# All attention values behind the second projection, the heads' high parts one projection sooner, another order of splits

### What is the reference?

```python
# x: (8, 64, 2048), all float32; w_q (2048, 4096), w_k and w_v (2048, 1024), w_o (4096, 2048)
x = x + cross_attention(layernorm(x), ctx)
h = layernorm(x)
q = (h @ w_q).reshape(B, S, 8, 4, 128)
k = (h @ w_k).reshape(B, S, 8, 128)
v = (h @ w_v).reshape(B, S, 8, 128)
scores = einsum("bqhgd,bkhd->bhgqk", q, k) * 128 ** -0.5
probs = softmax(where(causal, scores, -inf))
attn = einsum("bhgqk,bkhd->bqhgd", probs, v).reshape(B, S, 4096)
x = x + attn @ w_o
x = x + feed_forward(layernorm(x))
```

### Which lines change?

It has three parts, all for the turns of the loop. The multiplies of values and probabilities, which stood half behind the second and half behind the third projection, all stand behind the second; the second half writes banks 2 and 3, those of the scores, and no longer waits for the copies of the first half. ScalarE copies both halves behind its copy of q0, and makes the high parts of the heads (`heads_high`) behind its copy of v, not behind that of q1. The pieces of the weight are split in the order 0, 1, 2, 3, 6, 4, 5 in place of 0, 1, 2, 6, 3, 4, 5.

```diff
--- before.py
+++ after.py
@@ -767,7 +767,7 @@
 ROWS_OF = [0, 0, 1, 1, 1, 1, 0]
 COLS_OF = [0, 0, 1, 0, 0, 1, 1]
 FROM_RAW = {0: (0, 0), 1: (0, 1), 6: (1, 1)}
-SPLIT_ORDER = [0, 1, 2, 6, 3, 4, 5]
+SPLIT_ORDER = [0, 1, 2, 3, 6, 4, 5]
 PLACE_OF = [0, 1, 2, 0, 1, 2, 3]
 HELD_BY = [(0, 3), (0, 4), (0, 5), (1, 0), (1, 1), (1, 2), (0, 6)]
 
@@ -874,6 +874,7 @@
     ps_s = ps[:, 2:4, :].rearrange("p b (u q) -> p (b u) q", q=LQ)
     ps_p = ps[:, 4:6, :].rearrange("p b (u q) -> p (b u) q", q=P)
     ps_o = ps[:, 6:8, :]
+    ps_s_banks = ps[:, 2:4, :]
     ps_t = ps[:, 2:5, :]
     ps_r = ps[:, 5:8, :]
     ps_wq = ps[:, 2, :]
@@ -1034,7 +1035,7 @@
         return t[:, :, :, b2, :]
 
     def o_ps(b2):
-        return ps_o[:, b2, :].rearrange("p (r h q) -> p r h q", r=2, h=HG)
+        return ps[:, 6 + b2, :].rearrange("p (r h q) -> p r h q", r=2, h=HG)
 
     def strip(h):
 
@@ -1290,7 +1291,7 @@
         def heads_copy(g, half):
             for b2 in range(2):
                 act.wait_ge(pv_done, 4 * (g - 1) + 2 * half + b2 + 1)
-                act.activation(o_fresh(half, b2), o_ps(b2), ACT.Copy).then_inc(o_copied, 1)
+                act.activation(o_fresh(half, b2), o_ps(b2 - 4 * half), ACT.Copy).then_inc(o_copied, 1)
 
         def heads_high(g):
             act.wait_ge(o_sums, 4 * g)
@@ -1310,12 +1311,13 @@
                 act.activation(dst, ps_mm[:, n % 2, :].rearrange("p (b q) -> p b q", q=LQ), ACT.Copy).then_inc(proj_out, 1)
                 if n_wo and what == "k":
                     probs_t(g)
-                if n_wo and what == "q0":
-                    heads_copy(g, 0) if by_parts else heads_out(g, 0)
-                if n_wo and what == "v":
-                    heads_copy(g, 1) if by_parts else heads_out(g, 1)
-                if by_parts and what == "q1":
+                if by_parts and what == "q0":
+                    heads_copy(g, 0)
+                    heads_copy(g, 1)
+                if by_parts and what == "v":
                     heads_high(g)
+                if n_wo and not by_parts and what in ("q0", "v"):
+                    heads_out(g, 0 if what == "q0" else 1)
                 if what == "q1":
                     act.wait_ge(vt_done, g + 1)
                     act.activation(v[:], quad(ps_o, 0), ACT.Copy).then_inc(v_out, 1)
@@ -1726,13 +1728,12 @@
             else:
                 if isinstance(g, int):
                     pe.wait_ge(o_lo_done, 4 * (g - LAST) + 2)
-                else:
-                    pe.wait_ge(o_copied, 4 * (g - 1) + 2)
             for b2 in range(2):
                 part = slice(b2 * LQ, (b2 + 1) * LQ)
                 for r2 in range(2):
                     r = 2 * half + r2
-                    i = pe.matmul(ps_o[:, b2, r2 * 256:(r2 + 1) * 256], v[part, r, :], p_t[part, 2 * r:2 * r + 2, :],
+                    bank = ps_s_banks if half and not isinstance(g, int) else ps_o
+                    i = pe.matmul(bank[:, b2, r2 * 256:(r2 + 1) * 256], v[part, r, :], p_t[part, 2 * r:2 * r + 2, :],
                                   start=True, stop=True)
                 i.then_inc(pv_done, 1)
 
@@ -1811,8 +1812,10 @@
             project(g, 1)
             if n_wo:
                 attend_values(g, 0)
+            if n_wo and not isinstance(g, int):
+                attend_values(g, 1)
             project(g, 2)
-            if n_wo:
+            if n_wo and isinstance(g, int):
                 attend_values(g, 1)
             project(g, 3)
             values_transpose(g)
```

### What did one profiled run look like?

One profiled execution on the slowest core, in us unless ns is written; L12 is line 12 of the kernel. 1 busy time (PEld: TensorE's weight loads), 2 busy tenths in 40 slices (PEclk: granted clock), 3 DMA queues, 4 the chain that ended last, 5 costly groups with the idle time before them and its releaser, 6 DMA issues.

```text
span 1720.4 us, 22600 instructions
## 1 busy us (share of the span) xinstructions
PE 1639.5 (95%) x8893; PEld 1206.7 (70%) x8893; DVE 770.7 (45%) x1331; ACT 556.5 (32%) x790; POOL 487.0 (28%) x161
## 2 busy tenths in 40 slices
PE   7999999999999989989989899899899899999999
PEld 5555555655656478868768678688688688887877
DVE  3464645546454330255255353443542642138423
ACT  2334434334344332233232323322322322232221
POOL 0000000000010014366355365364564563350010
PEclk9999999999999989999999999999999999999999
DMA  9457567665766334223233133133223224220023
GB/s 337 152 186 235 196 209 226 200 213 188 255 217 204 131 91 151 74 74 101 70 98 98 49 98 98 49 122 98 65 83 107 70 90 146 98 98 25 25 74 123
DMA packets 178889, 224.58 MB, mean 131 GB/s; under 512 B 4241, under 2 KB 102545, under 8 KB 176049
## 3 DMA queue, kind: packets, MB, share of 16 engines
q1 hardware_dynamic: 178816, 223.56, 40.4%
HBM read 212.54 MB, written 11.01 MB: 130 GB/s over the span
## 4 chain that ended last, share of the span: by engine, by line
PE 55%; issue 25%; POOL 16%; DVE 2%; ACT 1%; DMA 0%; POOLq 0%; SPq 0%; DVEq 0%
PE ps L623 12%; PE ps L690 10%; PE ps L664 10%; POOL w_lo L1169 9%; POOL w_lo L1175 7%; PE ps L742 6%; PE ps L744 5%; PE ps L743 5%; PE ps L1861 1%; PE ps L635 1%; PE ps L1770 1%; PE ps L1772 1%; PE ps L1771 1%; PE ps L1674 0%; DMA xa_raw_a<-in_ctx 0%
## 5 line engine op out<-in xcount | busy, mean ns | idle before, releaser
L742 PE MATMUL ps<-h_hi,w_hi 128*128 128x512 f32 x800 | 315.9, 395 | 0.0
L744 PE MATMUL ps<-h_hi,w_lo 128*128 128x512 f32 x800 | 311.7, 390 | 0.0
L743 PE MATMUL ps<-h_lo,w_hi 128*128 128x512 f32 x800 | 311.5, 389 | 0.0
L1169 POOL TENSOR_TENSOR w_lo<-raw,w_hi 128x2048 fp32r<-128x2048 f32 (+1 forms) x52 | 212.4, 4089 | 342.5 <-ACT w_hi L1234 295.2
L442 ACT ACTIVATE xa_ct<-ps 128x512 f32<-128x512 f32 x256 | 153.2, 599 | 186.3 <-PE ps L623 115.5
L577 DVE COPY xa_ct<-ps 128x321 f32<-128x321 f32 (+1 forms) x256 | 117.5, 459 | 210.7 <-PE ps L623 135.9
L664 PE MATMUL ps<-xa_ct,xa_q_t 128*64 128x384 f32 x1024 | 184.7, 490 | 0.0
L1770 PE MATMUL ps<-w_hi,wo_a_hi 128*128 128x512 f32 x336 | 137.8, 410 | 47.4 <-DVE wo_a_lo_t L1490 37.1
L742 PEld LDWEIGHTS ps<-h_hi,w_hi 128*128 128x128 f32 x800 | 150.3, 188 | 34.7 <-ACT sa_q_t L1310 2.0
L744 PEld LDWEIGHTS ps<-h_hi,w_lo 128*128 128x128 f32 x800 | 150.2, 188 | 31.9
L743 PEld LDWEIGHTS ps<-h_lo,w_hi 128*128 128x128 f32 x800 | 150.4, 188 | 30.0
(11 more groups left out here) (238 smaller groups left out, 2344.5 us busy)
## 6 DMA issues: line engine op xcount, KB each, us to landing
xa_raw_a<-in_ctx SPq DMA_DIRECT2D x32, 1536.0 KB
xa_raw_b<-in_ctx SPq DMA_DIRECT2D x32, 1536.0 KB, 6.7
raw<-in_L_attn_w_q SPq DMA_DIRECT2D x32, 1024.0 KB, 5.9
raw<-in_L_attn_w_o SPq DMA_DIRECT2D x30, 1024.0 KB, 5.0
raw<-in_L_attn_w_k SPq DMA_DIRECT2D x8, 1024.0 KB, 5.8
raw<-in_L_attn_w_v SPq DMA_DIRECT2D x8, 1024.0 KB, 5.8
xa_xq<-in_x SPq DMA_DIRECT2D x8, 512.0 KB, 5.1
xa_raw_a<-in_ctx SPq DMA_DIRECT2D x32, 128.0 KB
```

The source lines that it names most:

```text
L742: pe.matmul(out, hi, mov_hi, start=first, stop=False)
L743: pe.matmul(out, hi, mov_lo, start=False, stop=False)
L744: return pe.matmul(out, lo, mov_hi, start=False, stop=last)
L1169: pool.tensor_tensor(w_lo[:, n % 2, part], raw[:, n % 2, part], w_hi[:, n % 2, part].bitcast(F32), ALU.subtract).then_inc(w_lo_done, 1)
```

### What were the times without the change?

| | before |
|---|---|
| median of 3 runs | 1722.24 us |
| profiled execution, its own time | 1722.19 us |
| its span | 1720.4 us |
| mean granted TensorE clock | 0.984 |
| PE busy | 1639.5 us (95%) |
| DVE busy | 770.7 us (45%) |
| ACT busy | 556.5 us (32%) |
| POOL busy | 487.0 us (28%) |

### What did the forecast say?

The prediction took TensorE to bound the loop's six turns, back to back except for one wait per turn. Wait 37, slow clock 15 and split order 4 made 56 us off 1722.2: 1666 us, range 1657 to 1682.

### What happened to the run time?

The edit saved 2.6% of the run time.

The changed kernel takes 1678.12 us (median of 4 runs, 1676.99 to 1678.94) against 1722.05 us for the kernel before (median of 4): 44 us less, a ratio of 0.9742 with a 95% interval from 0.9725 to 0.9759. The forecast was 1666 us, 1657 to 1682.

A forecast was written before the change was run, and what follows sets the result against it.

The forecast's parts named there:

- the wait for the heads' low parts: Behind the fourth projection, the output product's first block waits 6.2 us in six turns; removing it saves 37 us.
- the clock's 15 us: After that wait, 12 multiplies take 5.20 us at half clock instead of 2.7; 2.5 us saved per turn, six turns.
- the order's 4 us: In the second block, splitting the fourth piece before the seventh saves perhaps 0.7 us per turn, 4 us in six.
- Back to back except at one place per turn: In the six middle turns, TensorE multiplies without pause except before the first block of the output product.
- The first block then stands as the second does and starts without a new wait: Behind the fourth projection, the low parts end some 5 us before the block can begin, so no wait replaces the old.
- only moved: The values' own multiplies merely change place, into banks free then; no saving was counted for them.
- The way to a slower kernel: VectorE's earlier sums and the fourth projection's weight split slow each other, some 10 us wait per turn: about 1730 us, slower 0.02.

### Why was the prediction right, and where it was wrong?

**The main cause is the wait for the heads' low parts, and it was read rightly.** In the kernel before, TensorE stood 6.2 us in each of six turns (37.1 us) until VectorE had made the low parts of the heads. With the high parts made one projection sooner that wait is 0. With the high parts alone put back behind the fourth projection it is 37.1 us again and the kernel takes 1719.06 us, against 1678.12 with the whole change and 1722.38 before. The gain of 44 us lies in the loop: 37.1 us are this wait, 4.6 us are shorter block products and 3.5 us come from the values' multiplies standing in one place and no longer in two.

**TensorE's standing still is what lowered its clock: right.** The prediction took the 12 slow multiplies behind the wait (5.20 us at a granted clock of 0.51, in place of 2.7 us) for a consequence of it. With 24 multiplies put into each wait of the kernel before, the products behind it ran at 1.00. Its size, 15 us, was that of one turn taken six times; over the six turns it was 6 to 12 slow multiplies a turn, and 11.5 us. The Trainium skill, page "TensorE: Matmul & The Clock Gate", Part 1, has it that the throttled state is the default and activity releases it; the trace agrees, 0.51 behind 6.2 us of standing still and 1.00 behind busy stretches.

**The step that was mis-sized: the clock's 15 us and the order's 4 us were added to the wait's 37 us as if each could be had alone.** The sum was 56 us, measured were 44, inside the range. Both sizes missed, in opposite directions, and that they partly cancelled is luck. With the old order of the splits and all else changed, the kernel took 1692.56 us: wait and clock together gave 30 us, not the 52 forecast. The new order then gave 14.4 us, not 4.

The reason is that TensorE's speed does not decide when the fourth product of the first block begins. GpSimd splits its weight piece. It begins the block's third piece 2.1 to 2.2 us behind the block's start, and the third, seventh and fourth piece take it 9.1 us, whatever the clock was: the distance from the first to the fourth product was 11.35 us in the kernel before, with 6 to 12 multiplies at half clock (11.33 to 11.36 us in the six turns), and 11.31 us in the changed kernel with the old order, with none. At full clock TensorE comes to the fourth product sooner and waits 2.87 us, so the full clock gained nothing there. And behind this wait the clock falls again (granted 0.67 over the next 5.2 us), in all six turns, 10.7 us in sum: the block became longer, 23.88 us in place of 22.15. The kernel before with its wait filled by multiplies shows the same: full clock at the block's start, 11.34 us to the fourth product, the same 2.87 us wait, and 1734.02 us, slower than before. With the fourth piece split ahead of the seventh the distance is 9.61 us. The waits shrink only from 21.7 to 15.7 us in all, but one long wait becomes two of 1.15 and 1.06 us, behind which the clock stayed at 1.00. So the order was worth its 6 us of waiting and the clock's fall behind the long wait besides.

**"Back to back except at one place per turn": not quite.** In the kernel before TensorE also waited 10.3 us in front of other block products, up to 1.5 us at a time. These were the first signs that the engines which supply the blocks were nearly as late as the heads' low parts.

**"The first block then stands as the second does and starts without a new wait": half wrong.** It starts without one: the low parts end 2.4 us ahead of it, where some 5 us were forecast, because the last of them took 2.88 us beside GpSimd and not 0.69. But inside the block TensorE waits 2.2 us a turn. VectorE's weight sums and GpSimd's low parts run side by side there and slow each other: sums of 1.22 us take 3.4 us, GpSimd's pieces of 2.4 us up to 3.4. The same two sums took 3.33 and 3.42 us in the kernel before, so this could have been read there. With two of the sums cut to 64 columns of 1024 the kernel took 1668.53 us, 9.6 us less, and the waits fell from 15.7 to 5.9 us. That is most of the missing 12 us, though it counts the shorter work of the two sums with the slowing. With the seventh piece split last, 1671.68 us, the waits for GpSimd fell from 8.8 to 2.9 us. The Trainium skill, page "GPSIMD Engine Reference", section "Key points", says that GpSimd shares its SBUF interfaces with VectorE and that this tells on instructions with two SBUF inputs; the trace agrees: the sums have two and slow down, while the additions to the rows, with one input in PSUM, kept 0.69 us beside GpSimd.

**That the values are "only moved" was wrong.** It gave their new place no share in the gain. With the second half of the values behind the third projection, as before, and the high parts early, the kernel took 1700.08 us, 22 us more. Of these, 3.5 us are the place itself, two stretches of these multiplies in place of one (0.58 us a turn), and 3.4 us are low parts that come 0.6 us late. The rest, 14 us, is in the first block: ScalarE stands 2.7 us a turn for VectorE's sums of the heads, and all that is behind them on both engines, the weight sums above all, comes later; the wait for the first addition grows from 1.2 to 2.0 us a turn, and the clock falls behind it in three of the six turns.

**The way to a slower kernel did not come about.** The sums on VectorE and the split of the fourth projection's weight did slow each other (the last of the head sums took 5.09 us in place of 0.69), but no wait arose in front of that projection.

### What carries over to other kernels?

When a wait is removed, ask what the engines behind it did with that time, the slow stretch after it included: a supplier that was hidden behind them sets the next wait, and terms that lie in one chain may not be added. A simple test is the distance from the block's start to the product that needs the supplier: where it stays the same at either clock (11.35 and 11.31 us here), a faster TensorE gains nothing up to that product. A wait costs twice where TensorE's clock falls behind it, so splitting one wait into short ones can pay more than the waiting saved; read the granted clock of the stretch behind each wait, and in every turn, since the turns differ. And price a two-input VectorE operation by what it takes while GpSimd runs, not by its time alone.

### What did the runs show of the hardware that was not expected?

The slowing of VectorE beside GpSimd is not in proportion to its work: sums of 64 columns took 2.37 and 2.44 us, low parts of 512 columns 2.88 us (0.69 alone), and sums of 1024 columns 3.4 us (1.22 alone). For the last two the surplus is about 2.2 us, close to the length of one of GpSimd's instructions (2.4 us), and a head sum of 512 columns that met one of 4.64 us took 5.09 us, 4.4 us more than alone: as if the operation stood until that instruction had ended. GpSimd's own instruction took 3.4 us in place of 2.4 where a sum of 1024 columns ran beside it, and 2.4 us where the sum had 64.

The clock falls at different places in different turns of the same kernel. With the old order the wait is 2.87 us in each turn, and the clock fell in all six: at once in three of them, and one, two and four multiplies behind the wait in the others; 7 or 8 multiplies were slow, and 14 in one turn. The 2.0 us wait with the late values was followed by half clock in three turns of six (7 or 8 slow multiplies) and left the clock at 1.00 in the other three. Behind the 1.15 and 1.06 us waits of the changed kernel it stayed at 1.00 in all six.
